# A retimed placement plan in a fused attention and int8-style FFN kernel: tables that say in which of 64 units each piece of work is issued

### What is the reference?

```python
q = (x @ Wq) -> 16 heads of 32;  k, v = x @ Wk, x @ Wv -> 4 heads of 32, each used by 4 query heads
attn = softmax(q k^T / sqrt(32));  x = layernorm(x + (attn v) @ Wo)
w_scale = max|W| / 127 per output row;   w_q = clip(round(W / w_scale), -128, 127)
x_scale = max|x| / 127 per token;        x_q = clip(round(x / x_scale), -128, 127)
x = layernorm(x + (x_q @ w_q^T) * x_scale * w_scale + bias)
```

### Which lines change?

Only numbers in the three tables change. No instruction is added or taken away, and every wait stays. Six projections stand in fewer units, with more passes in each (Q3, V and Q2 of MIDDLE, Q1 and Q2 of FIRST, tile 1 of the output projection of LAST); Q2 of a middle batch goes with all its 12 passes into unit 43. Two are cut finer (K of FIRST, tile 3 of the output projection of MIDDLE). Many other entries move by one or two units, and a few by more (in `load_sp`, `norm2_act`, `stats2_dve`). Entries at index 0 of FIRST for the closing of a group have no work behind them.

```diff
 MIDDLE = dict(
-    front_pe={Q3: (0, 1, 2), 0: (6,), 1: (8,), 2: (13,), 3: (17,), K: (19, 20, 22), Q0: (24, 25, 26), V: (30, 31, 32), VT: (34,), Q1: (36, 38), Q2: (43, 44, 45)},
-    front_act={Q3: 2, 0: 6, 1: 8, 2: 14, 3: 17, K: 22, Q0: 26, V: 32, VT: 34, Q1: 37, Q2: 49},
-    front_dve={Q3: 4, 0: 6, 1: 8, 2: 14, 3: 17, K: 22, Q0: 28, Q1: 38, Q2: 49},
-    sums_pe=(7, 23, 39, 53),
+    front_pe={Q3: (0, 1), 0: (6,), 1: (8,), 2: (11,), 3: (17,), K: (19, 20, 22), Q0: (24, 25, 26), V: (30, 32), VT: (34,), Q1: (36, 38), Q2: (43,)},
+    front_act={Q3: 3, 0: 5, 1: 8, 2: 13, 3: 17, K: 22, Q0: 25, V: 32, VT: 34, Q1: 38, Q2: 49},
+    front_dve={Q3: 4, 0: 5, 1: 9, 2: 13, 3: 17, K: 22, Q0: 28, Q1: 38, Q2: 50},
+    sums_pe=(7, 21, 39, 53),
     inv_act=(7, 23, 39, 53),
-    correct_dve=(8, 23, 40, 56),
+    correct_dve=(8, 23, 40, 55),
     scale_dve=(8, 24, 40, 57),
-    norm_dve=(9, 26, 40, 58),
-    max_pe=(11, 26, 42, 58),
-    max_hi_act=(11, 26, 43, 60),
-    max_lo_dve=(11, 27, 43, 60),
-    o_hi_act=(11, 28, 41, 63),
-    o_lo_dve=(11, 29, 42, 63),
-    wo_pe=((9, 13), (26, 27, 28), (40, 41), (49, 51)),
-    load_sp=(12, 12, 33, 48),
-    res1_dve=(18, 29, 41, 51),
-    stats1_dve=(19, 29, 41, 52),
-    rstd1_pool=(24, 30, 44, 55),
-    norm1_act=(21, 31, 44, 53),
+    norm_dve=(9, 25, 41, 58),
+    max_pe=(11, 26, 42, 60),
+    max_hi_act=(9, 25, 44, 60),
+    max_lo_dve=(12, 28, 44, 60),
+    o_hi_act=(10, 30, 42, 62),
+    o_lo_dve=(11, 29, 44, 63),
+    wo_pe=((9, 13), (26, 27, 28), (40, 41), (49, 50, 51)),
+    load_sp=(11, 15, 34, 48),
+    res1_dve=(19, 28, 41, 51),
+    stats1_dve=(20, 29, 41, 52),
+    rstd1_pool=(22, 32, 44, 56),
+    norm1_act=(21, 31, 43, 53),
     maxx_dve=(21, 32, 43, 55),
-    round_act=(22, 33, 45, 55),
-    xq_pe=(23, 35, 46, 57),
-    xq_act=(23, 36, 46, 58),
-    add_bias_dve=(24, 38, 47, 61),
-    ffn_pe=(24, 37, 46, 60),
-    rescale_dve=(24, 37, 46, 60),
-    res2_dve=(24, 37, 47, 61),
-    stats2_dve=(25, 38, 47, 62),
-    rstd2_pool=(30, 36, 54, 63),
-    norm2_act=(31, 46, 54, 63))
+    round_act=(22, 33, 45, 56),
+    xq_pe=(23, 35, 46, 58),
+    xq_act=(23, 34, 45, 58),
+    add_bias_dve=(24, 37, 47, 62),
+    ffn_pe=(24, 36, 46, 60),
+    rescale_dve=(24, 36, 46, 60),
+    res2_dve=(24, 36, 47, 61),
+    stats2_dve=(25, 37, 49, 62),
+    rstd2_pool=(28, 36, 54, 63),
+    norm2_act=(30, 46, 51, 63))
 FIRST = dict(
-    front_pe={Q3: (0, 1, 3, 4), 0: (6,), 1: (10,), 2: (12,), 3: (14,), K: (17, 18, 19), Q0: (24, 25), V: (29, 31, 33), VT: (34,), Q1: (37, 39, 40), Q2: (41, 42, 44, 45)},
-    front_act={Q3: 5, 0: 8, 1: 10, 2: 11, 3: 15, K: 19, Q0: 27, V: 32, VT: 35, Q1: 39, Q2: 46},
-    front_dve={Q3: 5, 0: 8, 1: 10, 2: 12, 3: 15, K: 22, Q0: 28, Q1: 40, Q2: 54},
-    sums_pe=(6, 23, 34, 53),
-    inv_act=(7, 23, 39, 55),
-    correct_dve=(8, 24, 39, 56),
-    scale_dve=(7, 25, 41, 57),
-    norm_dve=(7, 25, 44, 61),
-    max_pe=(10, 26, 43, 59),
-    max_hi_act=(9, 25, 42, 60),
-    max_lo_dve=(11, 26, 43, 60),
-    o_hi_act=(14, 26, 46, 61),
-    o_lo_dve=(25, 29, 45, 63))
+    front_pe={Q3: (0, 1, 3, 4), 0: (7,), 1: (10,), 2: (12,), 3: (14,), K: (16, 18, 20, 21), Q0: (24, 25), V: (30, 32, 34), VT: (35,), Q1: (37, 39), Q2: (41, 44, 45)},
+    front_act={Q3: 3, 0: 8, 1: 10, 2: 12, 3: 14, K: 22, Q0: 25, V: 33, VT: 35, Q1: 39, Q2: 46},
+    front_dve={Q3: 6, 0: 8, 1: 10, 2: 12, 3: 15, K: 22, Q0: 27, Q1: 40, Q2: 52},
+    sums_pe=(12, 23, 35, 54),
+    inv_act=(5, 23, 39, 53),
+    correct_dve=(11, 24, 41, 54),
+    scale_dve=(0, 24, 41, 57),
+    norm_dve=(12, 24, 44, 63),
+    max_pe=(9, 26, 42, 59),
+    max_hi_act=(12, 25, 42, 59),
+    max_lo_dve=(12, 26, 42, 60),
+    o_hi_act=(7, 27, 45, 63),
+    o_lo_dve=(17, 29, 48, 63))
 LAST = dict(
     front_pe={Q3: (0, 1)},
-    front_act={Q3: 4},
+    front_act={Q3: 3},
     front_dve={Q3: 4},
     sums_pe=(6, 21, 38, 54),
-    inv_act=(7, 22, 37, 53),
-    correct_dve=(6, 24, 40, 56),
-    scale_dve=(8, 25, 40, 57),
-    norm_dve=(9, 25, 41, 57),
-    max_pe=(10, 27, 40, 59),
-    max_hi_act=(9, 27, 41, 58),
-    max_lo_dve=(12, 27, 43, 61),
-    o_hi_act=(10, 26, 43, 57),
-    o_lo_dve=(12, 26, 42, 62),
-    wo_pe=((8, 13, 14), (25, 26, 27), (39, 42), (49, 51, 52)),
-    load_sp=(11, 17, 40, 49),
-    res1_dve=(13, 27, 41, 53),
-    stats1_dve=(15, 28, 41, 53),
-    rstd1_pool=(18, 30, 46, 55),
-    norm1_act=(19, 31, 43, 56),
-    maxx_dve=(19, 31, 43, 57),
-    round_act=(21, 33, 45, 57),
-    xq_pe=(22, 35, 46, 59),
+    inv_act=(6, 22, 39, 54),
+    correct_dve=(7, 23, 39, 57),
+    scale_dve=(7, 24, 40, 57),
+    norm_dve=(9, 25, 42, 57),
+    max_pe=(10, 27, 41, 55),
+    max_hi_act=(8, 29, 44, 57),
+    max_lo_dve=(12, 29, 43, 54),
+    o_hi_act=(11, 26, 45, 57),
+    o_lo_dve=(11, 26, 42, 63),
+    wo_pe=((7, 12, 13), (26, 27), (39, 42), (49, 51, 53)),
+    load_sp=(12, 15, 35, 44),
+    res1_dve=(14, 27, 40, 50),
+    stats1_dve=(15, 29, 40, 53),
+    rstd1_pool=(19, 32, 44, 55),
+    norm1_act=(19, 30, 45, 55),
+    maxx_dve=(19, 31, 45, 59),
+    round_act=(20, 32, 45, 57),
+    xq_pe=(22, 34, 46, 59),
     xq_act=(21, 34, 45, 59),
-    add_bias_dve=(23, 37, 52, 63),
-    ffn_pe=(22, 36, 46, 61),
-    rescale_dve=(23, 36, 47, 63),
-    res2_dve=(23, 37, 51, 63),
-    stats2_dve=(25, 37, 55, 63),
-    rstd2_pool=(29, 43, 58, 63),
-    norm2_act=(30, 43, 57, 63))
+    add_bias_dve=(23, 37, 50, 63),
+    ffn_pe=(22, 36, 46, 62),
+    rescale_dve=(22, 36, 47, 61),
+    res2_dve=(23, 37, 47, 63),
+    stats2_dve=(25, 40, 54, 63),
+    rstd2_pool=(30, 43, 58, 60),
+    norm2_act=(27, 44, 58, 63))
```

### What does the profiler show before the change?

The page is one execution under the profiler, slowest core; times in us unless marked ns, Lnnn a source line. Parts: engine busy times, 40 slices in busy tenths (PEclk is TensorE's granted clock), DMA queues, the critical chain, the costliest instruction groups (busy, mean ns, idle before and its releaser), DMA issues.

```text
span 834.7 us, 12189 instructions
## 1 busy us (share of the span) xinstructions
PE 746.7 (89%) x3723; PEld 439.1 (53%) x3752; DVE 641.3 (77%) x1135; ACT 479.8 (57%) x872; POOL 550.0 (66%) x668
## 2 busy tenths in 40 slices
PE   6789988998999989999899989999899989988874
PEld 5455554565455654566455654566455654544431
DVE  4687776787978788788877888787877889786457
ACT  3155565565656656566666556665666656565634
POOL 3318765777777577757767686857767776968622
PEclk9889999999999999999999999999999999998995
DMA  7441213132231322223231322323231421300001
GB/s 199 118 129 45 68 43 107 31 98 71 62 109 47 86 68 88 64 73 80 77 103 34 95 64 66 101 59 92 73 97 27 115 66 52 114 27 26 28 13 51
DMA packets 41200, 61.89 MB, mean 74 GB/s; under 512 B 10432, under 2 KB 12480, under 8 KB 41136
## 3 DMA queue, kind: packets, MB, share of 16 engines
q1 hardware_dynamic: 40064, 58.43, 25.1%
q0 software_dynamic: 1072, 2.69, 1.3%
HBM read 20.71 MB, written 8.39 MB: 35 GB/s over the span
## 4 chain that ended last, share of the span: by engine, by line
issue 34%; POOL 28%; PE 18%; ACT 6%; POOLq 6%; DVE 4%; SPq 1%; DMA 1%; DVEq 0%; ACTq 0%
POOL prob_sum L986 26%; POOLq L995 4%; PE st_bank L373 4%; ACT probs L609 3%; PE s_bank L364 3%; PE o_bank L391 3%; DVE row_max L770 2%; PE front_bank L319 2%; POOLq L993 2%; PE tail_bank L319 1%; PE z_bank L405 1%; POOL rs L996 1%; POOL rs L992 1%; PE st_bank L319 1%; PE front_bank L326 1%
## 5 line engine op out<-in xcount | busy, mean ns | idle before, releaser
L770 DVE TENSOR_REDUCE row_max<-s_bank 128x1 f32<-128x512 f32 x512 | 338.9, 681 | 86.7 <-PE s_bank L364 85.2
L609 ACT ACTIVATE probs<-st_bank 128x512 f32<-128x512 f32 x512 | 292.0, 596 | 167.1 <-PE st_bank L373 157.3
L986 POOL TENSOR_TENSOR prob_sum<-prob_sum,probs 128x512 f32<-128x512 f32 x248 | 309.9, 1282 | 4.9 <-ACT probs L609 4.8
L373 PE MATMUL st_bank<-q_stack,k_stack 98*128 98x512 f32 x512 | 226.3, 444 | 13.2 <-ACT probs L609 7.4
L364 PE MATMUL s_bank<-k_stack,q_stack 96*128 96x512 f32 x512 | 213.7, 420 | 22.0 <-DVE row_max L770 20.8
L986 POOL TENSOR_TENSOR prob_sum<-probs 128x512 f32<-128x512 f32 x128 | 160.5, 1283 | 79.1 <-PE z_bank L405 59.6
L373 PEld LDWEIGHTS st_bank<-q_stack,k_stack 98*128 98x128 f32 x512 | 97.3, 190 | 102.2 <-ACT probs L609 42.2
L364 PEld LDWEIGHTS s_bank<-k_stack,q_stack 96*128 96x128 f32 x512 | 98.5, 192 | 67.5 <-DVE row_max L770 41.5
L391 PE MATMUL o_bank<-probs,v_tok 128*32 128x512 f32 x1024 | 124.6, 605 | 0.0
L991 POOL TENSOR_TENSOR rs<-mv,small 128x1 f32<-128x1 f32 x64 | 12.1, 189 | 146.1 <-DVE mv L816 146.1
L391 PEld LDWEIGHTS o_bank<-probs,v_tok 128*32 128x32 f32 x1024 | 27.0, 110 | 60.3 <-issue 54.1
(11 more groups left out here) (190 smaller groups left out, 983.3 us busy)
## 6 DMA issues: line engine op xcount, KB each, us to landing
q_stack<-q_parts SPq DMA_DIRECT2D x357, 64.0 KB, 2.0
x_tok<-in_L_attn_x SPq DMA_DIRECT2D x36, 256.0 KB, 3.8
y_sb<-in_L_attn_x SPq DMA_DIRECT2D x28, 256.0 KB, 2.7
out<-z_sb SPq DMA_DIRECT2D x28, 256.0 KB, 2.1
k_stack<-k_parts SPq DMA_DIRECT2D x90, 64.0 KB, 2.0
probs<-in_L_attn_Wq SPq DMA_DIRECT2D x1, 1024.0 KB, 10.1
prob_sum<-in_L_attn_Wo POOLq DMA_DIRECT2D x4, 256.0 KB, 8.1
q_stack<-neg_max SPq DMA_DIRECT2D x64, 8.0 KB, 1.8
```

The source lines that it names most:

```text
L373: nc.tensor.matmul(st_bank[:, j % 2, :], k_stack[0:STACK_M, p, j, kt * P:(kt + 1) * P], q_stack[0:STACK_M, i, j, :], start=True, stop=True ...
L609: nc.scalar.activation(probs[:, kt, j, :], st_bank[:, j % 2, :], ACT.Exp, scale=SCALE).then_inc(exp_done, 1)
L770: nc.vector.tensor_reduce(row_max[:, i % 2, j * QT + qt:j * QT + qt + 1], s_bank[:, qt % 2, :], AX_X, ALU.max).then_inc(max_done, 1)
L986: nc.gpsimd.tensor_tensor(prob_sum[:, j, :], first, probs[:, kt, j, :], ALU.add).then_inc(sum_done, 1)
```

### How long did it take before?

| what | us |
|---|---|
| median of 3 runs | 838.55 |
| lowest and highest run | 836.49, 839.56 |
| span of the profiled execution | 834.7 |

### What was expected?

PE was taken to bound the kernel, 82.4 of 95.3 us in a middle segment. Six middle segments at -2.7 (-16.2), FIRST -1.0 and LAST -1.5 sum to -18.7, giving 820 us, range 809 to 834.

### Faster or slower?

The edit saved 1.5% of the run time.

| | us |
|---|---|
| median of 4 runs after | 826.09 (824.24 to 828.31) |
| median of 4 runs before | 839.05 (836.49 to 839.79) |
| ratio | 0.9849, 95% interval 0.9819 to 0.9879 |
| span of the profiled execution | 822.4, its own time 824.24 |

The change makes the kernel 1.5% faster. The page's first part of the changed kernel, against the earlier trace rows: the same instructions, PE's share higher because the span is shorter.

What follows compares the result with a forecast made beforehand.

Steps and rivals of the forecast that it cites:

- Unit 46: Middle segment, tile 2's quantization: evacuation moved to unit 45, first norm to 43; evacuation 0.8 us sooner, term -0.7 us.
- The walk: Following a middle segment unit by unit with trace durations, asking what stands behind each moved entry; gave -2.7 us a segment.
- Units 53 to 7: Segment end and next start: `correct` in DVE's idle time, -0.8 us; Q3 as 6+6 passes, -0.65; together -1.45.
- Units 9 to 13: Middle segment: low part of x one unit later, tile 2's transposes in unit 11, shorter PE waits; -0.55 us.
- Batch 0: FIRST: Q1's last passes one unit earlier, so Q2's wait in unit 41 for Q1's low part falls away; -1.0 us.
- Batch 7: LAST: moves like those of MIDDLE's tail; -1.5 us, an estimate between nothing and 3.4.
- The clock: Rival: thin score pairs in units 44 and 45 bring half clock, 2 us per middle segment; 832 us, chance 0.05.
- DVE sets the pace: Rival: DVE's dense stretches absorb other gains, only `correct` and FIRST's gain remain; 833 us, chance 0.17.
- ACT held: Slower rival: ACT waits ahead of its partners in units 5, 9, 25, 34, 43; +10 us, 848, chance 0.07.

Runs made afterwards that it cites:

- Q2 in three: The changed kernel with Q2 of MIDDLE put back into units 43, 44 and 45 instead of all in 43; 820.85 us, ratio 0.9786.
- the experiment on the end of a segment: The kernel before with seven MIDDLE entries of the change for tile 3 and the last group's closing, units 51 to 63, no piece changed; 837.61 us.
- the FFN moved: Q2 in three, with the FFN matmuls and rescaling of tile 2 of MIDDLE moved from unit 46 to 47; 827.99 us, ratio 0.9868.
- the last batch mended: Q2 in three, with the attention output of tile 2 in LAST brought forward to about unit 41; 820.28 us, ratio 0.9791.
- front of the first batch: The kernel before with only the three front rows of FIRST (PE, ACT, DVE) from the change; 838.4 us, ratio 1.0004.
- queue order: The kernel before with seven MIDDLE entries of the change on ACT and DVE, no passes moved; 834.97 us, ratio 0.996.
- `correct` earlier: The kernel before with one MIDDLE entry of the change, the last `correct` in unit 55 instead of 56; 837.92 us, ratio 0.9983.
- quantization earlier: The kernel before with tile 2's first norm in unit 43 instead of 44 and its transpose's evacuation in 45 instead of 46; 836.79 us, ratio 0.9969.
- FFN and projection later: The last batch mended, with MIDDLE's tile 2 FFN and rescaling in unit 47 and tile 3's output projection in 50 and 51; 832.74 us.

### Why the range held, and which steps were off

The forecast was 820 us with 809 to 834, faster; the median is 826.09. Sign and range held, but that the time came so near is in good part luck: the middle segments gave 5.1 us where 16.2 was forecast, and batches 0 and 7 gave 6.0 where 2.5 was. With the low clock out of the middle the time is 820.85 (Q2 in three), and that is chance too: smaller terms in the middle and larger ones at both ends.

*Unit 46, -0.7 forecast.* Units 43 to 46 gave -0.80, but the two entries alone only -0.39, so the size is right by luck. The wait was 1.10 and not the 1.32 of the incomplete row, and it fell by 0.41. The walk's 0.8 us is a slip as well: by its own terms the evacuation could start at 397.59 + 0.65 = 398.24, which is 0.2 before 398.44 and not 0.8. The other half of the gain goes with POOL's earlier inverse deviation (the norm of tile 2 starts 2.93 us after the scores of unit 43 instead of 3.33), which the walk did not have. The price forecast for holding the exponential (none, as PE has Q2 in hand) was right.

*Units 53 to 7, -1.45 forecast.* This step failed in its cause. Measured: -0.57 in units 56 to 60 and -0.21 in units 0 to 6. The `correct` in DVE's idle time, to which I gave 0.8, is worth 0.16. I took an engine's unbroken run after an idle moment for a chain that shifts as one; with the `correct` gone from it, its row maxima wait for PE's scores. In the changed kernel ACT's wait for POOL before the last norm is 3.56 us instead of 3.40, and POOL's for the statistics 2.20 instead of 2.83:

```profile
416.80 0.81 ACT L658 ACTIVATE z_sb<-z_sb,rs 128x512 f32<-128x512 f32 x1 [3.56 <-POOL rs L996]
```

```profile
415.41 0.19 POOL L991 TENSOR_TENSOR rs<-mv,small 128x1 f32<-128x1 f32 x1 [2.20 <-DVE mv L816]
```

What units 56 to 60 gained came from the seven entries of the experiment on the end of a segment, which gives the same -0.57; that the rounding, the transpose and the transposed maxima do it among them was not separated, but the rounding without its transpose gave back 0.41 of its 0.52. Q3 in two pieces is worth about 0.2, not 0.65.

*Units 9 to 13, -0.55 forecast.* Measured -0.19. Tile 2's transposes do fill unit 11, but bring a wait of their own, which the walk named without giving it a price:

```profile
337.31 0.66 PE L326 MATMUL front_bank<-ident,x_tok 128*128 128x128 f32 x4 [0.59 <-DVE x_lo L745]
```

*Batch 0, -1.0 forecast.* The cause named is refuted. PE still waits for Q1's low part, 0.98 us where the earlier trace rows had 0.99:

```profile
102.53 0.50 PE L319 MATMUL front_bank<-x_hi,wq_hi 128*128 128x512 f32 x1 [0.98 <-DVE q_parts L748]
```

Units 39 to 41 gave 0.25. The 3.1 us came from units 16 to 23 (-0.5), 29 to 35 (-0.7), 47 (-1.0), 59 (-0.6) and 63 (-1.3), with 1.2 given back in units 0 to 14, 24 to 28 and 53 to 58. Unit 47 was a wait for DVE's row maximum, which is gone:

```profile
113.21 0.50 PE L364 MATMUL s_bank<-k_stack,q_stack 96*128 96x512 f32 x1 [1.23 <-DVE row_max L770]
```

The front rows alone bring the gain of unit 63 and of units 16 to 23, but lose 2.2 us in units 6 to 14 and 29 to 35; units 47 and 59 need the closing entries, and which of these does it stays open.

*Batch 7, -1.5 forecast.* Measured -2.9. The product with the values in unit 31 ran at 1.2 GHz before and no longer does, and the unit goes from 5.39 to 2.83 us; the other units up to 30 gave 1.0 together. Unit 45 became 2.1 us longer, by its wait of 2.59 us for the low part of o. This is near the upper end of the estimate (3.4), which named the clock.

*The clock, chance 0.05.* It came true in part: in four of six segments, right behind the units named, at 1.55 us and not 2. It costs 6.2 us, and 1.3 us for a drop in batch 2 of before fell away. The reason I gave against it, that the middle segments read 1.00 with thin stretches in them, does not carry over to other stretches, and it did not hold for all of them: batch 2 of the kernel before reads 0.98, with a drop in units 58 to 61. A chance of 0.05 was too low. The Trainium skill, "TensorE: Matmul & The Clock Gate", "What's actually happening", has the throttled clock as the default that activity lifts; the drops in units 46 and 47 agree with that (11 of 18 segments with Q2's passes in one unit, none of 18 with them spread, below).

*DVE sets the pace, chance 0.17.* Refuted. PE's waits for row maxima fell (its matmul rows from 2.2 to 0.8 us), and a segment without a drop is 1.9 us shorter with the same DVE rows (76.9 us).

*ACT held, chance 0.07.* The holds came on ACT, but did not reach PE. ACT's waits for POOL before the first norms grew from 3.1 to 5.5 us a segment, and it waits 1.46 us for the transposed maxima in unit 9; PE's matmul rows, which waited 0.9 us a segment for exponentials before, show no such wait any more.

A middle segment with no drop gained 1.92 us, against 2.7 forecast. Batch 1 gained only 0.6 after its drop is taken off: its unit 23, which waits for ACT's rounding, gained 0.3 where batch 3's gained 0.85, and the rest of the difference was not followed up.

### What carries over to other kernels?

A table entry is worth what its whole chain is worth: one entry moved alone gave 0.16 us, the partners moved together 0.6, and the long pieces without the rest of the change cost 2.3%. Passes that PE can do at any time were best left between short, waiting work here, since they cover its waits and there the clock stayed up: the same 12 passes in three units instead of one left the sum of units 43 to 46 as it was and took 5 us off the kernel. Before a wait is read from a row, look whether the row is complete: one missing record made 1.10 us into 1.32. Before a wait is moved, look what stands behind it in the next three units, for here the wait in unit 46 came back larger in 49 or 50 each time.

### What did the runs show of the hardware?

All counts here are of one profiled execution of each kernel. In the middle segments the granted clock falls to 1.2 GHz for stretches of 3.4 or 6.8 us, at the same units from execution to execution but not in the same batches. In the changed kernel, its repetition and the middle table alone, 11 of 18 middle segments drop in units 46 and 47; with Q2 in three in the changed order 0 of 18 do (that kernel, and those with the FFN moved and the last batch mended); with the long pieces alone 6 of 6, for 6.8 us each. A drop of 3.4 us cost 1.55 us in units 46 and 47 and 1.3 us in units 58 to 61. The kernels with Q2 in three in the order of before, or near it, drop in single segments too, in units 58 to 61 (before, one; front of the first batch, one; queue order, two) or 46 and 47 (`correct` earlier, one; end of a segment, two) or nowhere in the middle (quantization earlier), and the one with FFN and projection later once in units 50 and 51. Outside the middle the places move with the tables: with LAST as before the clock falls around unit 31 of batch 7 in 8 of 8 kernels, with the changed LAST, mended or not, in 0 of 6, but in units 45 to 47 in all 6; with the changed front rows of FIRST it falls in units 6 to 11 of batch 0 in 7 of 7 and not in units 60 to 63, with those of before in units 60 to 63 in 6 of 7 and not in units 6 to 11. What decides in which batches the clock falls stays open. It goes with the spread between runs: of the four runs of the changed kernel the two with mean clocks of 0.968 and 0.970 took 825.04 and 824.24 us, the two with 0.961 took 827.13 and 828.31.
